# Normalising the attention output on GpSimd instead of VectorE in a one-core attention and FFN kernel

**Trace summary.** The page is one execution under the profiler, slowest core; times in us unless marked ns, Lnnn a source line. Parts: engine busy times, 40 slices in busy tenths (PEclk is TensorE's granted clock), DMA queues, the critical chain, the costliest instruction groups (busy, mean ns, idle before and its releaser), DMA issues.

```text
span 1009.2 us, 18380 instructions
## 1 busy us (share of the span) xinstructions
PE 906.0 (90%) x6471; PEld 702.4 (70%) x6471; DVE 877.1 (87%) x1309; ACT 609.0 (60%) x1028; POOL 694.1 (69%) x523
## 2 busy tenths in 40 slices
PE   3725627999999999999999999999999999999996
PEld 2514516777777777777777777787778777777773
DVE  4899999999999999999999999999999999553132
ACT  2636634966576855876495657686487665543431
POOL 3556555888679866987778876986788787633323
PEclk9767767999999999999999999999999999999998
DMA  6010070005100510015000510042001300320001
GB/s 178 2 42 0 1 156 11 2 22 128 41 2 1 147 43 21 0 63 124 21 0 5 146 47 10 0 131 56 23 1 60 88 22 1 103 45 22 21 2 42
DMA packets 78318, 46.12 MB, mean 46 GB/s; under 512 B 39608, under 2 KB 72376, under 8 KB 78264
## 3 DMA queue, kind: packets, MB, share of 16 engines
q1 hardware_dynamic: 73400, 45.10, 17.0%
q10 hardware_dynamic: 4864, 0.32, 0.3%
HBM read 28.63 MB, written 16.78 MB: 45 GB/s over the span
## 4 chain that ended last, share of the span: by engine, by line
PE 41%; DVE 22%; POOL 13%; issue 13%; ACT 7%; DMA 2%; POOLq 0%; SPq 0%; DVEq 0%; ACTq 0%
PE ps_gate L629 11%; PE ps_acc L649 11%; PE ps_up L629 11%; DVE prod L1093 7%; POOL sum L933 4%; PE ps_w L589 4%; DVE fuse L1228 2%; POOL cent L458 2%; DVE ps_x L1102 2%; POOL flo L987 2%; DVE attn L1102 1%; PE ps_w L610 1%; DMA xr<-in_L_attn_x 1%; PE ps_w L581 1%; POOL frs L889 1%
## 5 line engine op out<-in xcount | busy, mean ns | idle before, releaser
L1093 DVE TENSOR_TENSOR prod<-ps_x,qkvl 128x2048 f32<-128x2048 f32 x128 | 290.9, 2280 | 2.4 <-POOL sum L933 1.4
L629 PE MATMUL ps_gate<-xhi,wg 128*128 128x256 f16 x1024 | 230.5, 273 | 0.4 <-DVE xlo L1219 0.4
L629 PE MATMUL ps_up<-xhi,wu 128*128 128x256 f16 x1024 | 230.5, 273 | 0.0
L629 PE MATMUL ps_up<-xlo,wu 128*128 128x256 f16 x1024 | 230.5, 273 | 0.0
L629 PE MATMUL ps_gate<-xlo,wg 128*128 128x256 f16 x1024 | 230.5, 273 | 0.0
L987 POOL TENSOR_TENSOR flo<-fuse,fhi 128x512 f16<-128x512 f32 x128 | 148.5, 1161 | 89.1 <-ACT fhi L834 88.3
L828 ACT ACTIVATE gact<-ps_gate,sgate 128x256 f32<-128x256 f32 x256 | 107.2, 470 | 159.4 <-PE ps_gate L629 158.6
L933 POOL TENSOR_TENSOR sum<-prod 128x1024 f32<-128x1024 f32 x64 | 151.4, 2365 | 30.3 <-DVE prod L1093 15.0
L924 POOL TENSOR_TENSOR sum<-prod 128x1024 f32<-128x1024 f32 x64 | 151.1, 2364 | 29.9 <-DVE prod L1093 20.1
L1228 DVE SCALAR_TENSOR_TENSOR fuse<-ps_up,sup,gact 128x256 f32<-128x256 f32 x256 | 110.1, 471 | 69.8 <-PE ps_up L629 61.8
L589 PE MATMUL ps_w<-wqkvl,xt 128*128 128x256 f32 x512 | 137.4, 408 | 21.9 <-ACT xt L747 13.3
(11 more groups left out here) (148 smaller groups left out, 1383.6 us busy)
## 6 DMA issues: line engine op xcount, KB each, us to landing
xb<-in_L_attn_x SPq DMA_DIRECT2D x64, 128.0 KB, 2.7
attn_rows<-ratt SPq DMA_DIRECT2D x16, 512.0 KB, 3.5
o<-attn_rows SPq DMA_DIRECT2D x32, 256.0 KB, 4.2
xr<-in_L_attn_x SPq DMA_DIRECT2D x16, 512.0 KB
out_x<-y SPq DMA_DIRECT2D x15, 512.0 KB
x<-in_L_ffn_w_gate SPq DMA_DIRECT2D x1, 1024.0 KB, 5.5
xr<-in_L_ffn_w_up SPq DMA_DIRECT2D x1, 1024.0 KB, 8.2
out_x<-y SPq DMA_DIRECT2D x2, 256.0 KB
```

Of the source, the lines that this page charges most:

```text
L629: mm = nc.tensor.matmul(ps[:, HALF * i:HALF * i + HALF], w[:, k, P * j:P * j + P], xs[:, k, rows], start=(k == 0 and part == 0), stop=(k = ...
L1093: nc.vector.tensor_tensor(prod[:, half].rearrange("p (s j k) -> p s j k", j=WIN, k=WIN), left[:, :, None, :].broadcast_to([P, 4 * WIN, WIN ...
```

**Timings so far.**

- time, median of 3: 1009.85 us (1009.82 to 1011.08)
- profiled execution, its time / its span: 1010.97 / 1009.2 us
- busy in the span: TensorE: 906.0 us (90%)
- VectorE: 877.1 us (87%)
- ScalarE: 609.0 us (60%)
- GpSimd: 694.1 us (69%)
- chain that ended last: PE 41%, DVE 22%, POOL 13%, issue 13%, ACT 7%, DMA 2%
- mean granted TensorE clock: 0.954 of full speed

**Reference program.**

```python
# one branch; q, k, v of 8 channels; windows of 8 tokens
attn = softmax(part(q) * scale @ swapaxes(part(k), -1, -2), axis=-1)
out = attn @ vw + lepe                      # lepe: 3x3 depthwise convolution of v
# both branches
att = concatenate([x1, x2], axis=-1) @ proj_w + proj_b
normed = (att - mu) * rsqrt(var + EPS) * ln_w + ln_b
tok = tok + normed
# whole
x = x + layernorm(attention(layernorm(x)))
x = x + layernorm(ffn(layernorm(x)))        # silu(x wg s) * (x wu s), then wd
```

**Patch.** For 15 of the 16 groups the multiplication of the attention output by the reciprocals moves from VectorE to GpSimd, ahead of the two additions that GpSimd had there. GpSimd waits for the sums and the reciprocals itself. VectorE does nothing in `attn_out` for these groups; for (0, 1) it does all, as before. A new wait on VectorE keeps the next denominators from being written into `ssum` before the multiplication of the group before has read it. The list of steps is the same.

```diff
--- before.py
+++ after.py
@@ -453,6 +453,17 @@
             eng.tensor_tensor(cat[:, :, :, HB:C], lepe[:, 1].rearrange("p t (h c) -> p h t c", c=HB),
                               attn[:, 1].rearrange("p t h c -> p h t c"), ALU.add).then_inc(cat_done, 1)
 
+        def normalise(eng, queue, at):
+
+            n = 2 * at[0] + at[1]
+            queue.wait_ge(sum_done, 2 * UNITS * n + 2 * UNITS)
+            queue.wait_ge(recip_done, n + 1)
+            o = attn[:].rearrange("p b w i c -> p (b w i) c")
+            eng.tensor_tensor(o, o, ssum[:].rearrange("p b s -> p (b s)")[:, :, None].broadcast_to(
+                [P, 2 * WIN * WIN, HB]), ALU.mult).then_inc(attn_done, 1)
+            queue.wait_ge(attn_done, n + 1)
+            add_attention(eng, at[1])
+
         def scale_norm(eng):
 
             eng.tensor_tensor(cent[:].rearrange("p h t c -> p (h t) c"), cent[:].rearrange("p h t c -> p (h t) c"),
@@ -933,12 +944,9 @@
                 nc.gpsimd.tensor_tensor(dst.rearrange("p (s j) -> p s j", j=4), s[:, :, 0:4], s[:, :, 4:8],
                                         ALU.add).then_inc(half_done, 1)
 
-            def attn_add(at, bank):
-                t, g = at
-                if on_vector(at):
-                    return
-                pool.wait_ge(attn_done, 2 * t + g + 1)
-                add_attention(nc.gpsimd, g)
+            def attn_out(at, bank):
+                if not on_vector(at):
+                    normalise(nc.gpsimd, pool, at)
 
             def cent_out(at, bank):
                 t, g = at
@@ -1031,7 +1039,7 @@
                     pool.wait_ge(lnw_done, 1)
                 cent_out(at, bank)
 
-            walk(pool, {"ln1_fin": ln1_fin, "token_bias": token_bias_first, "qk": qk, "pv": pv, "attn_out": attn_add,
+            walk(pool, {"ln1_fin": ln1_fin, "token_bias": token_bias_first, "qk": qk, "pv": pv, "attn_out": attn_out,
                         "cent_out": cent_out_first, "ffn_norm1": ffn_norm1,
                         "ffn_norm2": ffn_norm2, "finish": finish, "finish_last": finish_last,
                         "finish_add": finish_add, "fuse_lo": fuse_lo})
@@ -1125,6 +1133,7 @@
                 br = u // 2
                 if u % 2 == 0:
                     dve.wait_ge(exp_done, 2 * n + br + 1)
+                    need(dve, attn_done, n)
                     nc.vector.tensor_reduce(ssum[:, br, :], ps_x[br][:].rearrange("p (s j) -> p s j", j=WIN), AX.X,
                                             ALU.add).then_inc(ssum_done, 1)
                 products(at, u, 1)
@@ -1141,16 +1150,8 @@
                 nc.vector.reciprocal(ssum[:], ssum[:]).then_inc(recip_done, 1)
 
             def attn_out(at, bank):
-                t, g = at
-                n = 2 * t + g
-                dve.wait_ge(sum_done, 2 * UNITS * n + 2 * UNITS)
-                dve.wait_ge(recip_done, n + 1)
-                o = attn[:].rearrange("p b w i c -> p (b w i) c")
-                nc.vector.tensor_tensor(o, o, ssum[:].rearrange("p b s -> p (b s)")[:, :, None].broadcast_to(
-                    [P, 2 * WIN * WIN, HB]), ALU.mult).then_inc(attn_done, 1)
                 if on_vector(at):
-                    dve.wait_ge(attn_done, n + 1)
-                    add_attention(nc.vector, g)
+                    normalise(nc.vector, dve, at)
 
             def proj(at, u, bank):
                 t, g = at
```

**Outcome.** New time over old: 1.0066, so slower.

| | before | after |
|---|---|---|
| time, median, side by side (16 runs each) | 1010.59 us | 1017.5 us |
| ratio of the two, 95% interval | | 1.0066 [1.0054, 1.0079] |
| the profiled execution: time / span | 1010.97 / 1009.2 us | 1015.86 / 1014.1 us |
| VectorE busy | 877.1 us | 867.0 us |
| GpSimd busy | 694.1 us | 720.8 us |

What follows compares the result with a forecast made beforehand. TensorE and VectorE were taken as both nearly full in the steady part. Six transposes 1.0 us later add 6 us, the early part gives back 2.4: 3.6 us more, 1013.5 us, range 1007.5 to 1018.5.

Steps and rivals of the forecast that it cites:

- time off VectorE buys nothing in the steady part: From 500 to 600 us TensorE is busy 99.65 us and VectorE 97.97, so time off VectorE alone buys little.
- VectorE's lead wouldn't last: Middle tiles: the gain half a tile earlier is spent by 495.79, where VectorE already waits 0.45 us for TensorE's projection.
- the late transposes: Middle tiles: GpSimd's additions end later, so TensorE starts six transposes of the concatenation about 1.0 us later each, 6 us.
- the first group isn't neutral: Forecast took the transposes of a token tile's first group as neutral: TensorE comes no sooner than the later addition ends.
- the early gain of 2.4 us: Before 200 us, where VectorE is fuller than TensorE, two moved multiplications give back about 1.2 us each.

**Why the prediction was right in direction and gave only half the size.**

**The main cause.** In the middle tiles TensorE and VectorE were both almost full (99.65 and 97.97 us busy of 100), and TensorE is tied to GpSimd and VectorE by short waits. The multiplication takes 1.97 us on GpSimd against 1.21 on VectorE, and GpSimd had been waiting only 1.16 to 1.38 us for VectorE's. So GpSimd comes later by the difference, 0.6 to 0.8 us, at both groups of each tile. At the second group TensorE's transposes come late. At the first group, GpSimd's later half sum holds up a short VectorE operation that reads two inputs from SBUF, for 0.83 us more, and through it TensorE. With both, the tile's period went from 110.10 to 111.43 us, and 549.4 us of the middle became 556.3, which is the 6.9 us of the result. With only the first groups of the middle tiles moved the period rose by 0.86 us and the time by 0.50%; with only the second groups by 0.48 us and 0.31%. The new wait that the change puts on VectorE, for `ssum`, is no part of this: in the whole trace VectorE stands at it once, for 0.87 us at 77.44 us, and never in the middle tiles.

**Right: time off VectorE buys nothing in the steady part.** VectorE was busy 10 us less in all and the kernel became slower. (Fifteen multiplications of 1.22 us, some 18 us, were taken off; 5.4 us came back as the held `mv<-bst`, which counts as busy: 7.7 us in all instead of 2.3.) The forecast's reason that VectorE's lead wouldn't last was right in effect and wrong in place. It named a 0.45 us wait for TensorE's projection at the turn of the loop. After the change the same 0.45 us gap stands there with no releaser ("issue"), and the projection, which began at 495.42 and took 1.05 us, had ended 0.86 us before VectorE began at 497.33. So in the trace after the gap isn't a wait for TensorE. The lead was in fact spent some 2 us after the place of the multiplication, in waiting for ScalarE's `xhi` (VectorE's timeline after, then ScalarE's):

```profile
483.31 2.28 DVE L1101 TENSOR_TENSOR prod<-ps_x,qkvl 128x2048 f32<-128x2048 f32 x1
486.55 0.69 DVE L1220 TENSOR_TENSOR xlo<-ps_w,xhi 128x512 f16<-128x512 f32 x1 [0.96 <-ACT xhi L811]
487.55 0.69 DVE L1220 TENSOR_TENSOR xlo<-ps_w,xhi 128x512 f16<-128x512 f32 x1 [0.31 <-ACT xhi L811]
```

```profile
482.39 2.94 ACT L806 ACTIVATE o<-xr,frs 128x512 f32<-128x512 f32 x4 [2.15 <-POOL frs L902]
485.22 0.81 ACT L839 ACTIVATE gact<-ps_gate,sgate 128x256 f32<-128x256 f32 x2
485.94 0.58 ACT L811 ACTIVATE xhi<-ps_w 128x512 f16<-128x512 f32 x1
```

Before, the second of VectorE's two waited 0.21 us and the first not at all. ScalarE came to the first `xhi` straight from its own earlier work, which it had begun at 482.39, so a VectorE that is early by one multiplication waits there.

**Right in kind, too large: the late transposes.** The forecast gave 1.0 us for each of six, from a GpSimd multiplication of the same shape that takes 2.36 us. This one takes 1.97 us. Its second operand repeats each value eight times in a row, while the one used as the measure repeats a row of 16; that this makes the difference is only argued. The transposes came 0.62 us later, and with only the second groups moved a tile cost 0.48 us. TensorE's waits before the transposes of the second groups grew from 0.9 us to 4.0 in all, so this term came to about 3 us where the forecast had 6.

**Missed: the first group isn't neutral.** The forecast looked at the transposes of the first group, which did come in time: in the middle tiles TensorE doesn't wait there in either trace. It didn't look at what GpSimd does after its additions. Two half sums and other work later, its last half sum of the body ends 0.83 us later against VectorE's work, and the operation `mv<-bst`, which reads twice from SBUF, went from 0.39 to 1.22 us, ending with that sum within 0.04 us in both kernels. When the sum was made to start after the statistics, the operation took 0.17 us. The kernel's time stayed (1.0062 [1.0039, 1.0086] of that before), as the delayed sum made VectorE and TensorE wait elsewhere; so the price of the hold, 0.86 us a tile, is read from the run with only the first groups moved. The Trainium skill (page "SBUF — State Buffer", section "SBUF: two separate sides") says that a VectorE operation with two SBUF inputs and a GpSimd operation that reads SBUF exclude each other for a whole instruction, and that the one that comes second is blocked. By that rule, which the trace bears out here to 0.04 us, the short operation pays whatever is left of GpSimd's sum when it comes.

**Missed: the early gain of 2.4 us.** The forecast counted two multiplications off the fuller engine before 200 us. The profiled execution after does run 2.3 us ahead at 267 us, but it was ahead by 2.57 us already at the first half sum that waits on `attn` (60.59 instead of 63.16), before the first multiplication that moved, at 75 us. That lead is a difference between two executions (the granted clock of the first 100 us was 0.85 against 0.78), not of the change. From 67.30 to 267.79 before and from 64.73 to 265.49 after it is 200.5 and 200.8 us: nothing gained. With only these two multiplications moved the time was 0.9991 [0.9981, 1.0002] of that before. VectorE's rows show what stands against the two savings of 1.13 us (from the start of the multiplication at 75.54 to the next start at 76.67). Before:

```profile
75.54 1.21 DVE L1149 TENSOR_TENSOR attn<-attn,ssum 128x1024 f32<-128x1024 f32 x1
...
167.31 0.17 DVE L1046 TENSOR_TENSOR mv<-bst 128x8 f32<-128x8 f32 x1
```

After:

```profile
77.44 0.69 DVE L1137 TENSOR_REDUCE ssum<-ps_x 128x64 f32<-128x512 f32 x1 [0.87 <-POOL attn L462]
82.25 1.23 DVE L1110 TENSOR_REDUCE ps_x<-sum 128x256 f32<-128x1024 f32 x1 [0.79 <-POOL sum L935]
...
163.88 1.27 DVE L1054 TENSOR_TENSOR mv<-bst 128x8 f32<-128x8 f32 x1
```

Behind the first, VectorE waits 0.87 us at the new wait for `ssum` and 0.79 us for GpSimd's half sum, which follows the later additions; behind the second the short operation takes 1.27 us instead of 0.17. With only these two moved the same three are 0.88, 0.79 and 1.75 us. Each saving is used up, or nearly. That this is where the gain goes is argued from these rows; no run took one of the three away alone.

**The sum.** Forecast +6.0 - 2.4 = +3.6 us; measured +6.9, which is five middle tiles of 1.33 us, 6.7 us, and no early gain to be seen. The term that was there was 0.4 to 0.5 us a tile too large, the term that was missed was about 0.86 us a tile, and the credit of 2.4 us was not there.

**What to carry to other kernels.**

When work moves to an engine that was waiting for it, its cost there is its new duration less the wait that it replaces, and everything behind it on that engine comes later by this: follow the engine on through its whole round, not only to the next consumer. Look for short operations of VectorE with two SBUF inputs that take longer than elsewhere and end together with a GpSimd operation: the 0.83 us here stood in no list of waits, as it counts as busy. Before an early lead in one trace is credited to a change, compare both traces at a point ahead of the first changed instruction.

**What the runs showed of the hardware.**

- A VectorE tensor-tensor operation on 128x8 numbers took 0.17 us alone, and 0.39, 1.22 or, once, 1.75 us when a GpSimd addition ran, ending within 0.04 us of that addition's end. The long operation is shown as busy. VectorE's bn_stats operations, with one input, took 0.403 to 0.420 us each, those beside the same addition too.
- GpSimd's two-input multiplication of 128x1024 f32 took 1.97 us with reciprocals that repeat inside the row, and 2.36 us with weights that repeat from token to token, in the same kernel.
